# Graph network on one core: two sorted lists and the weights in one stage, and four smaller moves

**Trace summary.** The page is one execution under the profiler, slowest core; times in us unless marked ns, Lnnn a source line. Parts: engine busy times, 40 slices in busy tenths (PEclk is TensorE's granted clock), DMA queues, the critical chain, the costliest instruction groups (busy, mean ns, idle before and its releaser), DMA issues. The chain is left out here.

```text
span 5688.9 us, 98735 instructions
## 1 busy us (share of the span) xinstructions
PE 5181.5 (91%) x26836; PEld 4129.2 (73%) x26836; DVE 4208.4 (74%) x11839; ACT 2854.6 (50%) x4672; POOL 2148.8 (38%) x2211
## 2 busy tenths in 40 slices
PE   7998888779989999999999997969979988899899
PEld 6887777658768888888888886834449977455677
DVE  7887998768867777777777774458879943566566
ACT  5664444334445555555555553435548844455333
POOL 2222333245334444444444435734420066444000
PEclk8777999889999999999999998989989999899999
DMA  7994000046544444444444436979979988899799
GB/s 260 338 344 144 2 3 2 27 145 213 193 141 134 144 137 140 144 137 144 135 142 142 139 117 212 315 247 343 328 254 341 339 278 285 290 306 298 309 417 389
DMA packets 446586, 1196.96 MB, mean 210 GB/s; under 512 B 75814, under 2 KB 131516, under 8 KB 446426
## 3 DMA queue, kind: packets, MB, share of 16 engines
q1 hardware_dynamic: 256096, 648.12, 34.1%
q10 hardware_dynamic: 98554, 358.80, 16.0%
q0 software_dynamic: 91776, 188.25, 10.8%
HBM read 674.21 MB, written 566.42 MB: 218 GB/s over the span
## 5 line engine op out<-in xcount | busy, mean ns | idle before, releaser
L1959 POOL DMA_INDIRECT gi_a<-raw,all_dst_last x392 | 411.9, 1051 | 450.0 <-DVE gi_sum L2070 380.3
L1551 POOL DMA_INDIRECT gru_c<-context,all_src_last x392 | 471.8, 1204 | 116.9 <-issue 105.8
L1679 ACT ACTIVATE gru_new<-gru_pre,gru_bias 128x512 f32<-128x512 f32 x196 | 142.0, 724 | 740.1 <-DVE gru_pre L1749 740.1
L2149 ACT ACTIVATE go_aT<-go_yt,all_coef 128x512 f32<-128x512 f32 x392 | 296.6, 804 | 270.1 <-DMA go_yt<-yT 246.6
L1560 POOL TENSOR_TENSOR gru_rstd<-gru_rstd,all_minus_half 128x4 f32<-128x4 f32 x98 | 102.3, 1044 | 871.2 <-DVE gru_shift L1785 871.2
L647 DVE TENSOR_SCALAR sg_same<-sg_keyrow,sg_ids 128x128 f32<-128x128 f32 x784 | 211.6, 343 | 276.3 <-PE sg_keyrow L600 270.9
L615 PE MATMUL sg_total<-sg_msg,sg_same 128*128 128x256 f32 x1568 | 368.4, 389 | 51.6 <-DMA sg_msg<-z,all_dst_otherT 19.0
L2185 PE MATMUL go_prod<-all_w2b,go_aT 128*128 128x256 f32 x1568 | 364.2, 387 | 34.0 <-ACT go_aT L2149 29.9
L664 ACT COPY sg_out<-sg_total 128x512 f32<-128x512 f32 x392 | 229.4, 585 | 305.2 <-PE sg_total L615 305.2
L615 PEld LDWEIGHTS sg_total<-sg_msg,sg_same 128*128 128x128 f32 x1568 | 293.8, 192 | 104.6 <-issue 51.1
L2185 PEld LDWEIGHTS go_prod<-all_w2b,go_aT 128*128 128x128 f32 x1568 | 292.5, 191 | 106.2 <-ACT go_aT L2149 57.4
(11 more groups left out here) (389 smaller groups left out, 15515.7 us busy)
## 6 DMA issues: line engine op xcount, KB each, us to landing
raw<-sg_out SPq DMA_DIRECT2D x98, 1024.0 KB
yT<-gi_y ACTq DMA_DIRECT2D x196, 512.0 KB
go_yt<-yT SPq DMA_DIRECT2D x196, 512.0 KB
hT<-nrm_hT SPq DMA_DIRECT2D x98, 512.0 KB
gru_hT<-hT SPq DMA_DIRECT2D x98, 512.0 KB
nrm_x<-in_x SPq DMA_DIRECT2D x97, 512.0 KB
h<-nrm_h ACTq DMA_DIRECT2D x97, 512.0 KB
gru_x<-in_x SPq DMA_DIRECT2D x97, 512.0 KB
```

Of the source, the lines that this page charges most:

```text
L1551: pool.indirect_dma_start(c4[g % 4][:, k, :], None, ctx_dram, bass.IndirectOffsetOnAxis(ap=edges.last[:, n:n + 1], axis=0)).then_inc(s_c[g ...
L1959: pool.indirect_dma_start(a4[at.slot(4)][:, 2 * j:2 * j + 2, :].rearrange("p k c -> p (k c)"), None, raw, bass.IndirectOffsetOnAxis(ap=edg ...
L2149: act.activation(aT[s][:, c, :], yt[at.slot(4)][:, c, :], ACT.Relu, bias=coef[:, 1, c:c + 1], scale=coef[:, 0, c:c + 1]).then_inc(s_aT, 1)
```

**Starting point.**

| what | value |
|---|---|
| median of three runs | 5690.46 us (5689.99 to 5692.26) |
| the profiled execution | 5690.57 us, span 5688.9 us |
| PE busy, VectorE busy | 91%, 74% of the span |
| layer norm, 28 to 487 us | PE busy 430.96, VectorE 365.86, ScalarE 298.20 us; DMA engines busy 0.93 of the time at 333 GB/s |
| VectorE's waits for rows of x in 40 to 470 us | 27.1 us, 38 times |
| list by source and weights, 1117 to 1143 us | PE busy 8.23, VectorE 9.43 us |
| GRU, 1580 to 3430 us | PE busy 1834.35 of 1850 us; GpSimd 808.10 us |
| `gi2`, 4865 to 5280 us | PE busy 415.00 of 415 us |

**Task.**

```python
def _gin_conv(x, src, dst, n, W1, b1, gamma, beta, W2, b2):
    agg = jax.ops.segment_sum(x[src], dst, num_segments=n)
    h = x + agg
    h = jax.nn.relu(_batchnorm(h @ W1 + b1, gamma, beta))
    return jax.nn.relu(h @ W2 + b2)
...
    h = jnp.maximum(_layernorm(x, axis=-1), 0.0)
    x = x + _L0_gnn_ref(h, edge_index, ...)   # softmax over the edges of a source node, context, GRU
    h = jnp.maximum(_layernorm(x, axis=-1), 0.0)
    # _L1_gnn_ref:
    h = _batchnorm(h, g0, b0)
    h = relu(_gin_conv(h, src, dst, n, W1a, b1a, g1, bt1, W1b, b1b))
    h = _gin_conv(h, src, dst, n, W2a, b2a, g2, bt2, W2b, b2b)
    return x + relu(h)
```

**Modification.** Five moves. GpSimd scatters both lists in the sort, none in the GRU. The target list is read back in one stage together with the source list and the weights, one behind the other on each engine; that stage has two PSUM banks for turned weights where there were four. The first batch norm has no stage of its own: its instructions stand in the first edge-sum stage, behind each engine's loop over groups. In the layer norm, the stores of the turned rows are issued by ScalarE's queue, two groups behind, where SyncE's queue issued them three groups behind, between its loads. In the node sums VectorE computes the sum of group g+1 ahead of finishing group g-2, where it computed that of group g.

```diff
@@ sort_phase
-                    dve.tensor_tensor(by_dst.place[:, bass.ds(T * g, T)], before[1][:, :], inside[1][:, :], ALU.add).then_inc(s_place, 1)
...
-                        dve.wait_ge(s_scat[s], 16 * T * u)
-                    dve.tensor_tensor(place[s][:, :], before[0][:, :], inside[0][:, :], ALU.add).then_inc(s_place, 1)
+                        dve.wait_ge(s_scat[s], 32 * T * u)
+                    for l in range(2):
+                        dve.tensor_tensor(place[l][s][:, :], before[l][:, :], inside[l][:, :], ALU.add).then_inc(s_place, 1)
...
                     for k in range(T):
-                        pool.indirect_dma_start(by_src.sorted, bass.IndirectOffsetOnAxis(ap=place[g % 2][:, k:k + 1], axis=0),
-                                                by_src.pay[:, T * g + k, :], None).then_inc(s_scat[g % 2], 16)
+                        for l, edges in enumerate(lists):
+                            pool.indirect_dma_start(edges.sorted, bass.IndirectOffsetOnAxis(ap=place[l][g % 2][:, k:k + 1], axis=0),
+                                                    edges.pay[:, T * g + k, :], None).then_inc(s_scat[g % 2], 16)
@@ lists_and_weights_phase (new; sorted_list and prepare_weights are the bodies of the two old stages)
+            def _(sync):
+                src_sync(sync)
+                dst_sync(sync)
+                w_sync(sync)
+                src_landed(sync)
+                dst_landed(sync)
+                w_landed(sync)
...
+            def _(pe):
+                src_tensor(pe)
+                dst_tensor(pe)
+                w_tensor(pe)
...
+            def _(dve):
+                src_vector(dve)
+                dst_vector(dve)
+                w_vector(dve)
@@ norm_phase
                 def load(at):
                     if not at.below(4):
                         wait_alone(sync, s_h, at.g - 3, s_held)
                     rows_dma(sync, x, x4[at.slot(4)], at.g, dm, at.last(NG), s_x[at.slot(4)])
-                    if not at.below(3):
-                        store_hT(at.shift(-3))
...
+                def store_hT(at):
+                    act.wait_ge(s_turned, KC * at.g + KC)
+                    turned_dma(act, hT_out, hT[at.slot(4)], at.g, s_hTst[at.slot(4)], store=True)
...
                     rows_dma(act, h_out, h4[at.slot(4)], g, dm, at.last(NG), s_st[at.slot(4)], store=True)
+                    if not at.below(2):
+                        store_hT(at.shift(-2))
@@ gru_phase, gpsimd
                         fetch(g + 4)
-                    for t in (2 * g, 2 * g + 1):
-                        pool.indirect_dma_start(unsorted.sorted, bass.IndirectOffsetOnAxis(ap=unsorted.place[:, t:t + 1], axis=0),
-                                                unsorted.pay[:, t, :], None).then_inc(s_scat, 16)
-                pool.wait_ge(s_scat, 16 * dm.ET)
@@ pair_sums_phase (by_* are the bodies of the old first batch norm stage)
             gpsimd: the gathers of all groups
+                if beside is not None:
+                    by_gpsimd(pool)
                 for s in range(4):
                     pool.wait_ge(s_st[s], 16 * uses_of(dm.EG, s, 4))
...
                 over_all(pe, dm.EG, sums)
+                if beside is not None:
+                    by_tensor(pe)
                 pe.wait_ge(s_tail, 16)
...
                 over_all(dve, dm.EG, masks, behind=2)
+                if beside is not None:
+                    by_vector(dve)
                 dve.wait_ge(s_head, 32)
...
                 sync.dma_start(tails[:, :, :], raw.rearrange("(h p j) c -> p h j c", p=TH, j=P)[:, :, P - 1, :]).then_inc(s_tail, 16)
+                if beside is not None:
+                    by_sync(sync)
                 sync.wait_ge(s_tail, 16)
@@ gin_in_phase, vector
-                def step(at):
+                def node_sums(at):
                     g, s = at.g, at.slot(4)
                     dve.wait_ge(s_r[s], 32 * (at.use(4) + 1))
                     dve.wait_ge(s_a[s], 32 * (at.use(4) + 1))
...
+                node_sums(At(0, 0, 4))
+                def step(at):
+                    if not at.last(NG):
+                        node_sums(at.shift(1))
                     if not at.below(2):
                         finish(at.shift(-2))
                 over_all(dve, NG, step, lead=8)
```

More of the change, by code:

```diff
@@ L157, in uses_of @@
     return (groups + n - 1 - slot) // n
[L160 to L241, removed]
@@ new lines, in prepare_weights, with sync, landed, gpsimd @@
+def prepare_weights(C, sp, nc, whole, flipped, scaled, norm, offset):
+    b_att, g, b, m, v = norm
+    rows = sp.sb("rows", [P, 4, D])
+    root = sp.sb("root", [P, KC])
+    factor = sp.sb("factor", [P, D])
+    raw = [sp.sb(f"raw{j}", [P, w.shape[0] // P, D]) for j, (w, _) in enumerate(flipped)]
+    raw_scaled = sp.sb("raw_scaled", [P, KC, D])
+    bank = [sp.ps(f"bank{j}", [P, 512]) for j in range(2)]
+    scaled_ps = sp.ps("scaled_turn", [P, KC, D])
+    root_ps = sp.ps("root_row", [P, KC, P])
+    s_var, s_rows, s_whole, s_scaled = (sp.sem(n) for n in ("var", "rows", "whole", "scaled"))
+    s_raw = sp.sems("raw", len(flipped))
+    s_eps, s_root, s_root_row, s_turn, s_upper, s_lower, s_turn_scaled, s_link = (sp.sem(n) for n in (
+        "eps", "root", "root_row", "turn", "upper", "lower", "turn_scaled", "link"))
+    pieces = [(j, c, o, min(o + 4, w.shape[0] // P)) for j, (w, _) in enumerate(flipped) for c in range(KC)
+              for o in range(0, w.shape[0] // P, 4)]
+    def sync(sync):
+        with nc.allow_non_contiguous_dma(reason="a vector by feature"):
+            sync.dma_start(root[:, :], v.rearrange("(c p) -> p c", p=P)).then_inc(s_var, 16)
+        for j, (w, _) in enumerate(flipped):
+            sync.dma_start(raw[j][:, :, :], w.rearrange("(o p) c -> p o c", p=P)).then_inc(s_raw[j], 16)
+        for j, t in enumerate((b_att, g, b, m)):
+            sync.dma_start(rows[:, j, :], t.rearrange("(a c) -> a c", a=1).to_broadcast([P, D])).then_inc(s_rows, 16)
+        sync.dma_start(raw_scaled[:, :, :], scaled[0].rearrange("(o p) c -> p o c", p=P)).then_inc(s_scaled, 16)
+        for w, t in whole:
+            sync.dma_start(t[:, :, :], w.rearrange("(c p) o -> p c o", p=P)).then_inc(s_whole, 16)
+    def landed(sync):
+        sync.wait_ge(s_whole, 16 * len(whole))
+    def gpsimd(pool):
+        pool.wait_ge(s_eps, 1)
+        pool.tensor_tensor(root[:, :], root[:, :], C.minus_half[:, 0:KC], ALU.pow).then_inc(s_root, 1)
+    def tensor(pe):
+        for n, (j, c, o1, o2) in enumerate(pieces):
+            pe.wait_ge(s_raw[j], 16)
+            if n >= 2:
+                pe.wait_ge(s_lower, n - 1)
+            for o in range(o1, o2):
+                ins = pe.transpose(bank[n % 2][:, (o - o1) * P:(o - o1 + 1) * P], raw[j][:, o, c * P:(c + 1) * P], C.ident[:, :])
+            ins.then_inc(s_turn, 1)
+        pe.wait_ge(s_scaled, 16)
+        for c in range(KC):
+            for o in range(KC):
+                ins = pe.transpose(scaled_ps[:, c, o * P:(o + 1) * P], raw_scaled[:, o, c * P:(c + 1) * P], C.ident[:, :])
+        ins.then_inc(s_turn_scaled, 1)
+        pe.wait_ge(s_root, 1)
+        for c in range(KC):
+            ins = pe.matmul(root_ps[:, c, :], root[:, c:c + 1].to_broadcast([P, P]), C.ident[:, :], start=True, stop=True)
+        ins.then_inc(s_root_row, 1)
+    def scalar(act):
+        for n, (j, c, o1, o2) in enumerate(pieces):
+            act.wait_ge(s_turn, n + 1)
+            act.copy(flipped[j][1][0][:, c, o1 * P:o2 * P], bank[n % 2][:, 0:(o2 - o1) * P]).then_inc(s_upper, 1)
+    def vector(dve):
+        dve.wait_ge(s_var, 16)
+        dve.tensor_scalar(root[:, :], root[:, :], BN_A_EPS, None, ALU.add).then_inc(s_eps, 1)
+        for n, (j, c, o1, o2) in enumerate(pieces):
+            upper, lower = (part[:, c, o1 * P:o2 * P] for part in flipped[j][1])
+            dve.wait_ge(s_upper, n + 1)
+            split_lower(dve, lower, bank[n % 2][:, 0:(o2 - o1) * P], upper).then_inc(s_lower, 1)
+        link = Link(dve, s_link)
+        dve.wait_ge(s_rows, 64)
+        dve.wait_ge(s_root_row, 1)
+        link(dve.tensor_tensor(factor[:, :], root_ps.rearrange("p c n -> p (c n)"), rows[:, 1, :], ALU.mult))
+        link(dve.tensor_tensor(rows[:, 0, :], rows[:, 0, :], rows[:, 3, :], ALU.subtract))
+        link(dve.tensor_tensor(rows[:, 0, :], rows[:, 0, :], factor[:, :], ALU.mult))
+        link(dve.tensor_tensor(offset[:, :], rows[:, 0, :], rows[:, 2, :], ALU.add))
+        dve.wait_ge(s_turn_scaled, 1)
+        for c in range(KC):
+            link(dve.tensor_tensor(scaled[1][:, c, :], scaled_ps[:, c, :], factor[:, :], ALU.mult))
+    return sync, landed, gpsimd, tensor, scalar, vector
@@ L545, in _, with pair_sums_phase @@
                 sync.wait_ge(s_tail, 16)
-def pair_sums_phase(nc, dm, C, edges, rows_in, raw, tag):
+def pair_sums_phase(nc, dm, C, edges, rows_in, raw, tag, beside=None):
     W = 2 * D
@@ L565, in pair_sums_phase @@
```

(220 more changed lines are left out.)

59 lines of the change are left out of this document (removed).

**Forecast.** The prediction took the stages to stand one behind the other, each giving back only what its own last wait gives. Its terms, -15 - 9 - 7 - 3 + 5 - 5 = -34 us, gave 5656 us, range 5636 to 5680.

**Effect.** The edit hardly moved the run time (+0.45%).

The changed kernel took 5717.29 us (median of five runs, 5712.63 to 5719.61) where the kernel before took 5690.46 us: a ratio of 1.0045 with an interval of 1.0031 to 1.006, so it is slower by about 27 us. The profiled execution of after took 5712.63 us, with a span of 5710.9 us, 22.0 us more than before's.

What follows compares the result with a forecast made beforehand.

Steps and rivals of the forecast that it cites:

- The step that failed: First node sums: computing the sum a group ahead removes most of TensorE's 24.1 us wait for it; 15 us won.
- The second node sums ... nothing: Second node sums: TensorE is busy all of their time, so the sum a group ahead wins nothing.
- The two stages removed: Target-list reading and batch norm lose their own stages: about 9 us won, and 7 us of 10.9 after charging 4.
- The joint stage: Lists and weights together: weight transfers start earlier, second list and two banks fewer take most back; 3 us won of 26.
- The sort: Sort: eight scatters take 10 us of a group's 12.8 and fit under VectorE; the last group's four more cost 5 us.
- The rival that named the sort: Sort: doubled scatters hold VectorE 1 us per group, losing 49 us, about 5705 us; chance of any slower result 0.05.
- The scatters in the GRU: GRU: TensorE is busy 1834 of 1850 us, so the scatters that leave it give nothing.
- The layer norm: Layer norm: SyncE's next load no longer waits behind a turned store; 5 us won of VectorE's 27.1 us waits for rows.
- the terms without the node sums: Target list -9, batch norm -7, lists and weights together -3, sort +5, layer norm -5 us.

Runs made afterwards that it cites:

- the four experiments: Changed kernel with: old sum order, 5659.35 us; rows issued one group earlier, 5639.96; a wait added in second node sums, 5734.68; that wait with old order, 5651.16.

**Why the prediction was wrong.**

The main cause of the outcome is the node sums moved one group ahead. In the first node-sum stage VectorE then waited 91.7 us for the rows that it adds up, where it had waited 1.4, TensorE's wait for the sum grew from 24.1 to 63.9 us, and the stage went from 456.4 to 502.8 us. With that part alone undone the stage took 454.9 us and the kernel 5659.35 us, where the kernel before took 5690.57 us beside it.

- **The step that failed** was "with the sum a group ahead most of that goes; ... I take 15 us". TensorE did wait 24.1 us for the sum, but the prediction took for granted that the sum could start earlier, that is, that its rows had landed by then. It read TensorE as next to its own work and the DMA engines as nearly full, and did not ask when each transfer was issued. The rows leave SyncE's queue behind the degrees (for each node one more than its edges) of the group before, and that transfer waits until VectorE has finished y, the product, of a group four back. The rows had 10.5 us from issue to use; one step less left 6.0, and that was not enough. A stage priced at -15 us measured +46.4.
- **The gain was there on that condition, and larger than the 15 us forecast.** With the sums ahead and the rows issued one group earlier in the queue, the stage took 433.5 us, 22.9 less than before, and the kernel 5639.96 us. The loss is the coupling's, not the order's.
- **"The second node sums ... nothing"**: right, 418.8 us in both kernels. There SyncE's queue holds no degrees. When a bare wait of the same kind was put there, the stage took 16.2 us more with the sum ahead, and none more with the old order.
- **The two stages removed**: reading the target list was forecast at 9 us and gave 9.3; the batch norm at 7 us, and the stretch around it gave 5.9. Its root and its product do stand ahead of the carry (the sums that cross from one tile of edges to the next), as forecast: TensorE takes the carry up 7.8 us after the tails of the edge sums were asked for, where it had been 3.2, so 4.6 us where 4 were charged.
- **The joint stage** was forecast to win 3 us and won 0.2: from its first transfer to the next stage's first it took 26.83 us where the two stages had taken 27.05. VectorE takes both lists first, and TensorE waited 3.8 us for the first of the two banks.
- **The sort**: four more scatters behind the last places were forecast at 5 us; the drain grew by 3.8, from 14.3 us to 18.1. The rival that named the sort as the way to a slower kernel did not come: its loop took 589.4 us where it had taken 591.1 (587.6 to 595.4 in the four experiments' traces). The scatters in the GRU had cost nothing, as forecast (1812.5 us where it had been 1810.9).
- **The layer norm** was forecast at 5 us and gave 13.4 in this trace; in the four experiments' traces, which share its change, the last statistics start at 462.7 to 475.0 us against 479.2 before, so 4 to 17 us. VectorE's wait for rows of x, 27.1 us before, is gone from the longer waits of after. There the same kind of coupling was taken away: SyncE's next load had stood behind a store that waited for ScalarE. That this is the cause is argued and not shown, since the stores were not run by themselves.

So the terms without the node sums were forecast at -19 us together and measured at -31 with the sums' order undone (0.9933 to 0.9972 of the kernel before, so -38 to -16 us). Of the 12 us between, most is the layer norm's, which gave 16.5 us in the trace of that run. None of these four parts was undone alone; what each gave is read from its stretch.

**What to carry to other kernels.**

Before moving a consumer one step ahead, take from the timeline when its input is issued and when it is used, and see what the issue waits for: SyncE's queue issued in the order of its program here, so a load that needs nothing was held by the wait of the transfer ahead of it, and the wait for it of 1.4 us in the profile before told that the input was in time, not by how much. If the issue hangs on a result of the same engine that is moved ahead, lookahead is bought out of the transfer's own time; move the load ahead in its queue by the same number of groups. When a stage gets longer while its busiest engines have no more to do and the DMA engines get less busy (here 0.92 to 0.87), look for a loop through a queue before you look for a slower transfer.

**What the runs showed of the hardware.**

- A transfer of 512 KB of rows needed 6.0 and 6.7 us from issue to use in two groups looked at while two other streams and the gathers ran (issued at 4003.24 and 4007.89 us, used at 4009.25 and 4014.57 us, both behind a wait for it). The Trainium skill's fit in "DMA: Bandwidth & Descriptors", under "Anatomy of one DMA", made for transfers issued by GpSimd with a fixed 2.0 us and 436 GB/s, would give an estimate of 3.2 us; no run here shows one by itself. What a load needs in a full stage is to be read from that stage.
- The DMA engines' busy share was lower in the first node sums where they were limited by waiting for rows (0.87) than with the rows issued one group earlier (0.96). A share under full did not mean that rows came in time, and a share near full did not mean that they were late.
- Eight scatters per group on GpSimd, each 0.96 us with a gap of 0.30 us, ran beside VectorE's sort loop without making it clearly longer: 587.6 to 595.4 us in five traces, where four scatters had 591.1 in one.
